# Slot numbers laid over rows by SBUF transfers, one tile's selections on ScalarE, and the last two down-products in plain fp32

**Profiler page.** How to read it: one execution, slowest core, us unless ns; L and a number is a source line. 1 busy time by engine, 2 the same in 40 slices (tenths; PEclk the granted TensorE clock), 3 DMA queues, 4 the chain that set the end, 5 groups by cost and what they waited for, 6 DMA issues and landing times.

```text
span 238.3 us, 3709 instructions
## 1 busy us (share of the span) xinstructions
PE 220.3 (92%) x1208; PEld 154.3 (65%) x1216; DVE 172.0 (72%) x431; ACT 126.9 (53%) x262; POOL 89.2 (37%) x136
## 2 busy tenths in 40 slices
PE   8879998999998779998999998998999999999993
PEld 3346544654565246686788967665888888888861
DVE  2689776662388878795451798888888888888873
ACT  2426557678523452532535675975545455454551
POOL 5235998020849800000680303243533543453000
PEclk9999999999999999999999999999999999999998
DMA  6416769100000000000051000000113112200002
GB/s 224 131 44 182 274 138 368 71 0 0 4 0 0 0 1 3 0 3 0 13 166 46 0 3 1 0 0 0 47 45 88 45 50 68 64 0 0 3 0 88
DMA packets 6152, 12.92 MB, mean 54 GB/s; under 512 B 1139, under 2 KB 2259, under 8 KB 5878
## 3 DMA queue, kind: packets, MB, share of 16 engines
q1 hardware_dynamic: 5302, 11.91, 16.2%
q10 hardware_dynamic: 832, 0.78, 1.1%
HBM read 10.78 MB, written 0.52 MB: 47 GB/s over the span
## 4 chain that ended last, share of the span: by engine, by line
PE 73%; DVE 15%; ACT 5%; issue 3%; DMA 1%; POOL 1%; DVEq 0%; another core or an unknown queue 0%; ACTq 0%; POOLq 0%
PE bank L1979 6%; PE bank L1983 6%; PE bank L1980 6%; PE bank L1342 6%; PE bank L1482 5%; PE bank L1468 5%; PE bank L1423 4%; PE bank L1829 3%; PE bank L2016 3%; PE bank L2013 3%; PE bank L1816 3%; DVE att L746 3%; PE bank L2014 3%; PE bank L1994 3%; DVE smax L599 2%
## 5 line engine op out<-in xcount | busy, mean ns | idle before, releaser
L1280 ACT ACTIVATE arena_d<-bank,bias 128x512 f32<-128x512 f32 x34 | 23.4, 687 | 31.1 <-PE bank L1983 31.1
L935 DVE SCALAR_TENSOR_TENSOR arena_d<-bank,bias,arena_d 128x512 f32<-128x512 f32 x34 | 25.4, 750 | 10.2 <-ACT arena_d L1280 10.1
L599 DVE TENSOR_REDUCE smax<-bank 128x3 f32<-128x462 f32 (+2 forms) x44 | 25.2, 620 | 8.4 <-PE bank L1423 8.3
L1101 ACT ACTIVATE arena_c<-bank 128x512 f32<-128x512 f32 x40 | 22.6, 598 | 10.2 <-PE bank L1482 5.3
L1979 PE MATMUL bank<-arena_b 128*128 128x512 f32 x68 | 27.0, 397 | 0.4 <-DVE arena_d L946 0.4
L1983 PE MATMUL bank<-arena_b 128*128 128x512 f32 x68 | 26.6, 392 | 0.0
L1980 PE MATMUL bank<-arena_b 128*128 128x512 f32 x68 | 26.5, 389 | 0.0
L494 POOL CAST arena_b<-rec 128x512 fp32r<-128x512 f32 x17 | 13.4, 788 | 28.5 <-PE bank L2016 28.5
L946 DVE TENSOR_TENSOR arena_d<-arena_d,bank 128x512 f32<-128x512 f32 x32 | 21.8, 682 | 0.6 <-PE bank L1994 0.3
L1287 ACT CAST arena_a<-arena_d 128x512 fp32r<-128x512 f32 x34 | 20.8, 611 | 2.0 <-DVE arena_d L946 2.0
L953 DVE TENSOR_TENSOR arena_a<-arena_d,arena_a 128x512 fp32r<-128x512 f32 x30 | 21.0, 700 | 0.7 <-ACT arena_a L1287 0.7
(11 more groups left out here) (262 smaller groups left out, 485.2 us busy)
## 6 DMA issues: line engine op xcount, KB each, us to landing
rec<-in_rec SPq DMA_DIRECT2D x17, 257.0 KB, 2.7
arena_d<-in_fc SPq DMA_DIRECT2D x1, 2048.0 KB, 8.8
fc<-in_fc SPq DMA_DIRECT2D x1, 2048.0 KB, 7.7
arena_a<-yhi SPq DMA_DIRECT2D x14, 64.0 KB, 2.0
x<-in_x SPq DMA_DIRECT2D x2, 256.0 KB, 4.3
out<-x SPq DMA_DIRECT2D x2, 256.0 KB, 2.0
arena_a<-ylo SPq DMA_DIRECT2D x7, 64.0 KB, 2.0
pack<-in_pack ACTq DMA_DIRECT2D x1, 382.0 KB, 5.0
```

What stands on the lines that cost most here:

```text
L599: dve.tensor_reduce(dst, src, AX.X, ALU.max).then_inc(Z["max_done"], 1)
L935: dve.scalar_tensor_tensor(to[:, k % 2, :], bank[:, 2 + k % 2, :], bias[:, u % SPLITS, 1:2], sil[:, k % 2, :], ALU.add, ALU.mult).then_inc ...
L1101: act.activation(pT[:, n % RING, :], bank[:, 3 + n % 2, :], ACT.Exp, scale=float(DH) ** -0.5)\
L1280: act.activation(sil[:, k % 2, :], bank[:, k % 2, :], f, bias=bias[:, STEPS[k][0] % SPLITS, 0:1])\
```

**Timings so far.**

- Median of 3 runs: 239.96 us (239.8 to 240.47)
- The profiled execution: 240.11 us, span 238.3 us
- TensorE clock granted: 0.997 of full speed
- Busy: PE, PEld, DVE, ACT, POOL: 220.3, 154.3, 172.0, 126.9, 89.2 us
- Chain that ended last: PE 73%, DVE 15%, ACT 5%, issue 3%, DMA 1%, POOL 1%
- First mixture, slot numbers known to last scatter: about 91.5 to 130.1 us
- Last addition on VectorE, last store issued: 235.17 to 235.86 us, 235.9 us
- Store of a half of the output, from issue to landing: 2.0 us
- A record of 257 KB from memory, from issue to landing: 2.7 us
- ScalarE 128x512 from a bank; one table load: 0.60 to 0.69 us; 1.28 us

**Task.**

```python
# first mixture: xf 1024 x 128, n = 8 experts, k = 128 tokens for each
scores = softmax(xf @ gate_w.T)
vals, idx = top_k(scores.T, k)                 # tokens of each expert
y = layernorm(xf[idx.T]) * ln_w + ln_b
h = gelu(einsum('knd,nfd->knf', y, fc1s) + b1s)
out = (einsum('knf,ndf->knd', h, fc2s) + b2s) * vals.T[..., None]
xf = xf.at[idx.T.reshape(-1)].add(out.reshape(k * n, d))
# second mixture: x 1024 x 128, 32 experts, w_full holds the 8 chosen weights
gate = silu(einsum('th,ehi->eti', x, Wg) + bg)
up = einsum('th,ehi->eti', x, Wu) + bu
down = einsum('eti,eih->eth', gate * up, Wd) + bd
y = x + shared(x) + einsum('te,eth->th', w_full, down)
```

**Modification.** In the first mixture the slot numbers are repeated 16 times per expert on ScalarE (`slots_spread`) and turned as full tiles, so that the turned numbers lie on 128 rows, 16 equal ones for each expert. Transfers on the sync engine then copy 16 rows over 128 rows of a buffer, for one expert each, with a ring of four buffers; VectorE compares 1024 columns at once from SBUF. The selecting matmuls and their constants are gone. The last tile's one-hot matrix of the first group is made on ScalarE, as the rectified 1 - (i - slot)^2. Two of the second group's tiles move ahead of the turned selections on VectorE. At the end, the last two steps (`PLAIN = 2`) have no high and low halves in the down product: the hidden values themselves, in fp32, are the stationary operand, so the sums come out with tokens on the rows in banks of their own. The other sums are turned as before, and the last step's gate, up and additions go in two halves; the output is stored in three parts.

```diff
+PLAIN = 2
+FOLDED = NSTEP - PLAIN
+LAID = 4
+SQUARED = (7,)
 ...
+        def spread_count(e):
+            return laid_count(QUADS - 1 - (e + 1) % 2) + 16 * (e // 2 + 1)
+        def by_token(i):
+            return bank[:, 2 * i // TB * 2, i * P:(i + 1) * P]
 ...
 # sync engine
+            sp.wait_ge(Z["slotT_ready"], 2)
+            for e in range(E0):
+                if e >= 2:
+                    sp.wait_ge(Z["laid%d" % (e % 2)], spread_count(e - 2))
+                if e >= LAID:
+                    sp.wait_ge(Z["pickT_ready"], e - LAID + 1)
+                own = slotT[e * P // E0:(e + 1) * P // E0, None, :]
+                sp.dma_start(slotb[:, e % LAID, :], own.broadcast_to([P // E0, E0, T * P])).then_inc(Z["laid%d" % (e % 2)], 16)
 ...
-            for b in range(B):
-                sp.wait_ge(Z["out_ready"], b + 1)
-                sp.dma_start(out_d[:, b * TB:(b + 1) * TB], out[:, b * TB:(b + 1) * TB]).then_inc(Z["stored"], 16)
+            for n, (t0, t1) in enumerate(((0, TB), (TB, TB + 2), (TB + 2, T))):
+                sp.wait_ge(Z["out_ready"], n + 1)
+                sp.dma_start(out_d[:, t0:t1], out[:, t0:t1]).then_inc(Z["stored"], 16)
 # vector engine
-            def pick_turned(e, b):
-                dve.wait_ge(Z["slotb_psum"], 2 * e + b + 1)
-                dve.tensor_scalar(pickT[:, e, b * S:(b + 1) * S], bank[:, SLOT_BANKS[b], :], const("row"), None, ALU.is_equal)\
+            def pick_turned(e):
+                dve.wait_ge(Z["laid%d" % (e % 2)], spread_count(e))
+                dve.tensor_scalar(pickT[:, e, :], slotb[:, e % LAID, :], const("row"), None, ALU.is_equal)\
                     .then_inc(Z["pickT_ready"], 1)
 ...
             for t in range(T):
-                picks(0, t)
-            pick_turned(0, 0)
-            pick_turned(0, 1)
+                if t not in SQUARED:
+                    picks(0, t)
+            for t in range(*SECOND_PICKS[0]):
+                picks(1, t)
+            pick_turned(0)
             for e in range(E0):
                 if e in (0, E0 // 2 + 1):
                     slot_scores(2 * e // E0)
                 if e + 1 < E0:
-                    pick_turned(e + 1, 0)
-                    pick_turned(e + 1, 1)
+                    pick_turned(e + 1)
                 if e:
                     low_out(e - 1)
-                for t in range(*SECOND_PICKS.get(e, (0, 0))):
-                    picks(1, t)
+                    for t in range(*SECOND_PICKS.get(e, (0, 0))):
+                        picks(1, t)
 ...
+            def last_gated(h):
+                k, cs = NSTEP - 1, slice(h * S // 2, (h + 1) * S // 2)
+                dve.wait_ge(Z["sil_ready"], k + 1 + h)
+                dve.wait_ge(Z["up_psum"], k + 1)
+                dve.scalar_tensor_tensor(gu[:, k % 2, cs], bank[:, 2 + k % 2, cs], bias[:, STEPS[k][0] % SPLITS, 1:2],
+                                         sil[:, k % 2, cs], ALU.add, ALU.mult).then_inc(Z["gu_ready"], 1)
+            def last_weighted(h):
+                k, cs = NSTEP - 1, slice(h * S // 2, (h + 1) * S // 2)
+                n = sum(u > 0 for u, _ in STEPS)
+                dve.wait_ge(Z["upw_psum"], n)
+                dve.wait_ge(Z["gu_ready"], n + h)
+                dve.tensor_tensor(hh[:, k % 2, cs], gu[:, k % 2, cs], bank[:, 5 - k % 2, cs], ALU.mult)\
+                    .then_inc(Z["hh_ready"], 1)
+            def added(n, t0, t1, src, to):
+                dve.wait_ge(Z["outT_psum"], n)
+                return dve.tensor_tensor(out[:, t0:t1, :].rearrange("p t d -> p (t d)"), src,
+                                         to[:, t0:t1, :].rearrange("p t d -> p (t d)"), ALU.add)
-            for k in range(8, NSTEP):
+            for k in range(8, NSTEP - 1):
                 gated(k)
-                low_hidden(k - 1)
+                if k <= FOLDED:
+                    low_hidden(k - 1)
                 weighted(k)
-            low_hidden(NSTEP - 1)
-            for b in range(B):
-                dve.wait_ge(Z["outT_psum"], b + 1)
-                dve.tensor_tensor(out[:, b * TB:(b + 1) * TB, :].rearrange("p t d -> p (t d)"), bank[:, 6 + b, :],
-                                  x3[:, b * TB:(b + 1) * TB, :].rearrange("p t d -> p (t d)"), ALU.add)\
+            for h in range(2):
+                last_gated(h)
+                last_weighted(h)
+            added(1, 0, TB, bank[:, 6, :], x3).then_inc(Z["out_ready"], 1)
+            link(added(2, TB, T, bank[:, 7, :], x3))
+            for h in range(2):
+                added(3 + h, TB + 2 * h, TB + 2 * h + 2, bank[:, 2 * h, h * S // 2:(h + 1) * S // 2], out)\
                     .then_inc(Z["out_ready"], 1)
 # scalar engine
+            def squared(t):
+                for j in range(E0 // 2):
+                    ins = act.activation(pick[:, t, j, :], const("iota"), ACT.Square, scale=-1.0, bias=slot[:, t, j:j + 1])
+                ins.then_inc(Z["picked"], 1)
+            def picks_squared(t):
+                act.wait_ge(Z["picked"], 2 * SQUARED.index(t) + 1)
+                to = pick[:, t, 0:E0 // 2, :].rearrange("p e s -> p (e s)")
+                act.activation(to, f32(to), ACT.Relu, scale=-1.0, bias=onesrow[:, 0:1]).then_inc(Z["picked"], 1)
+            def slots_copied(b):
+                act.wait_ge(Z["slotT_psum"], b + 1)
+                act.copy(slotT[:, b * S:(b + 1) * S], bank[:, 3 + b, :]).then_inc(Z["slotT_ready"], 1)
+            def slots_spread(b):
+                ts = slice(b * TB, (b + 1) * TB)
+                act.copy(screp[:, ts], slot[:, ts, :, None].broadcast_to([P, TB, E0, P // E0])).then_inc(Z["sreps_ready"], 1)
+            act.wait_ge(Z["slot_ready"], 1)
             for b in range(B):
-                act.wait_ge(Z["slotT_psum"], b + 1)
-                if b == 0:
-                    act.wait_ge(Z["cleared"], 2)
-                act.copy(slotT[0:E0, b * S:(b + 1) * S], bank[0:E0, 3 + b, :]).then_inc(Z["slotT_ready"], 1)
+                slots_spread(b)
+            for b in range(B):
+                slots_copied(b)
+            for t in SQUARED:
+                squared(t)
+                picks_squared(t)
 ...
             def result(b):
-                act.wait_ge(Z["down_done"], LAST[b] + 1)
+                act.wait_ge(Z["down_done"], min(LAST[b], FOLDED - 1) + 1)
 ...
-            for k in range(8, NSTEP):
+            for k in range(8, NSTEP - 1):
                 silu(k)
-                high_hidden(k - 1)
+                if k <= FOLDED:
+                    high_hidden(k - 1)
             result(0)
-            high_hidden(NSTEP - 1)
+            for h in range(2):
+                silu_half(NSTEP - 1, h)
             result(1)
 # tensor engine
             def slots_turned(b):
+                pe.wait_ge(Z["sreps_ready"], b + 1)
                 for i in range(TB):
-                    ins = turn(bank[0:E0, 3 + b, i * P:(i + 1) * P], slot[:, b * TB + i, :])
+                    ins = turn(bank[:, 3 + b, i * P:(i + 1) * P], screp[:, b * TB + i].rearrange("p e j -> p (e j)"))
                 ins.then_inc(Z["slotT_psum"], 1)
-            def slots_of(e, b):
-                pe.wait_ge(Z["slotT_ready"], b + 1)
-                pe.wait_ge(Z["esel_ready"], 1)
-                if e:
-                    pe.wait_ge(Z["pickT_ready"], 2 * e + b - 1)
-                pe.matmul(bank[:, SLOT_BANKS[b], :], esel[:, e * P:(e + 1) * P], slotT[:, b * S:(b + 1) * S],
-                          start=True, stop=True).then_inc(Z["slotb_psum"], 1)
 ...
             gather(0, 0, 1)
             slots_turned(1)
-            gather(0, 1, 5)
-            slots_of(0, 0)
-            gather(0, 5, T)
-            slots_of(0, 1)
+            gather(0, 1, T)
             gather_scores(0)
             for e in range(E0 + 2):
 ...
-                if e + 1 < E0:
-                    slots_of(e + 1, 0)
-                    slots_of(e + 1, 1)
 ...
+            def plain_down(k, first):
+                u = STEPS[k][0]
+                for i in range(TB):
+                    if first:
+                        pe.wait_ge(Z["hh_ready"], k + 1)
+                    else:
+                        pe.wait_ge(Z["hh_ready"], k + 1 + 2 * i // TB)
+                    ins = pe.matmul(by_token(i), hh[:, k % 2, i * P:(i + 1) * P], rec[:, u % 3, 2 * P:3 * P],
+                                    start=(first and i % 2 == 0), stop=not first, skip_group_check=True)
+                    if not first and i % 2:
+                        ins.then_inc(Z["outT_psum"], 1)
 ...
             for k in range(8, NSTEP):
+                if k == NSTEP - 1:
+                    pe.wait_ge(Z["hh_ready"], k - 1)
+                    router_weights(k)
                 gate_and_up(k)
-                router_weights(k)
+                if k == NSTEP - 1:
+                    result_turned(0)
+                else:
+                    router_weights(k)
                 down(k - 2)
-            down(NSTEP - 2)
-            result_turned(0)
-            down(NSTEP - 1)
```

(54 more changed lines are left out.)

**After the run.** The kernel now needs 1.4% less time.

The kernel takes 236.67 us (236.52 to 236.84 in four runs) against 239.88 us before: a ratio of 0.9862 (0.9844 to 0.9879), 3.2 us less. The profiled execution spans 234.8 us instead of 238.3.

What follows compares the result with a forecast made beforehand. TensorE was taken to set the pace in both changed stretches, the routed layer and the last four steps with the stores. From 239.96 us, 3.2 and 1.8 us came off, giving 235.0 us, between 233.4 and 237.2.

Steps and rivals of the forecast that it cites:

- the forecast's sum was 5.0: Whole kernel: 3.2 us gained in the routed layer (first mixture) plus 1.8 us at the end, from 239.96 to 235.0 us.
- the 1.8 forecast: Last four steps of the second block with the stores: a shorter chain behind the last hidden values gains 1.8 us.
- its forecast 3.2: First block's routed layer: removed selecting matmuls and bank waits gain 3.8 us, 3.2 after allowing for new waits.
- Faster, forecast at 0.93: Whole kernel: chance 0.93 that the change makes it faster, 0.03 the same, 0.04 slower.
- 1.6 forecast up to there: Routed layer: 0.6 us gained up to the first expert and 1.0 by the first second layer.
- some ten microseconds before the first scatter wants them: Routed layer: transfers between SBUF rows replace slot matmuls and are issued about ten microseconds before the first scatter needs them.
- The forecast's margin of 0.6 us for new waits: Routed layer: new waits for hidden rows and low halves may take some back, lowering 3.8 us to 3.2.
- Its sentence on a slower kernel: Routed layer: ScalarE table reloads (1.28 us twice) and late transfers holding low halves 0.5 us or more give about 241.5 us; slower 0.04.
- the 3.8 that the forecast counted: Routed layer: 0.6 us up to the first expert, 1.0 by the first second layer, 2.2 in later experts.
- not 0.6: Routed layer's start: 0.6 us gained up to the first expert, with the gather ending about 0.5 us sooner.
- a last addition that ends 2.0 us sooner: Kernel's end: the last addition ends near 233.9 us instead of 235.86; 1.8 us was taken as the gain.
- four plain products and then two half additions: Kernel's end: only a plain product (four of 128 columns, 0.89 us) and two half additions follow the last hidden values.

**Why the kernel got faster, but by 3.2 us where the forecast's sum was 5.0.**

The main cause of what was measured: the last steps gave 1.9 us in the traces and 2.0 with their part alone, against the 1.8 forecast, but the first mixture gave only about 1.4 of its forecast 3.2. A transfer of slot numbers takes 4.4 us, the third is issued only when the first has landed, and the selection that waits for the third stands in VectorE's program ahead of expert 0's low half, which TensorE's first scatter needs. That wait costs 1.4 us: with the low half merely moved ahead of it the kernel took 235.32 us instead of 236.67. The measured time lies inside the forecast's range (233.4 to 237.2 us), 1.7 us above its sum of 235.0.

In the two profiled executions the parts add up: of 3.5 us, 1.4 are the first mixture's and 1.9 the end's. The other 0.2 lie ahead of the first selection, whose start moves by up to 0.6 us (91.29 to 91.87) among the runs that have the changed kernel's program up to there; so the table counts from it.

Where the first mixture stood at each point, in us from the first selection on VectorE, worked out from the starts in the timelines and, for the last line, the chains:

| | before | after | low half moved ahead |
|---|---|---|---|
| Expert 0's first layer starts | 6.43 | 6.18 | 6.19 |
| Expert 0's second layer starts | 9.77 | 8.63 | 8.66 |
| First scatter starts | 12.79 | 12.76 | 11.35 |
| Expert 4's first layer starts | 21.70 | 21.16 | 19.72 |
| After the last scatter | 38.66 | 37.27 | 35.79 |

- **Faster, forecast at 0.93, was argued rightly.** In the kernel before, the selecting matmuls did stand in the chain (2.5 us of 100 to 140 us), and the bank that VectorE freed late did hold TensorE: by the first second layer 1.14 us are gained, of 1.6 forecast up to there. Nearly all of it is lost again by the first scatter (12.79 and 12.76); the 1.4 us that remain come behind it.
- **The step that failed is the new transfers.** The forecast said they are issued some ten microseconds before the first scatter wants them, and gave them no price. Ten microseconds is true of the first (94.22 us, scatter at 104.05). But the scatter waits for the low half of expert 0, and in VectorE's program that stands behind the turned selection of expert 2, so behind the third transfer, issued at 98.65 us and landed at 102.96. The low half's own input had been written by 101.44 us. The forecast's margin of 0.6 us for new waits was meant for this place and was less than half of the 1.4 us. Its sentence on a slower kernel did name late transfers holding the low half; it put 0.5 us or more on every expert, where one wait of 1.4 us came at the first. From the fourth selection on VectorE does not wait for a transfer.
- **Why 4.4 us.** The nearest row of the kernel before was a record of 257 KB from memory, 2.7 us. With a quarter of the bytes (256 of 1024 slot numbers laid, so that the kernel leaves out the scatter of the others) a transfer took 2.3 us. By these two sizes 192 KB cost 2.1 us, about 94 GB/s, over a fixed part of about 1.6 us; the trace of the changed kernel shows 97 GB/s while the DMA engines were 91% busy. With the 16 source rows eight apart instead of side by side, and the bytes and the transfers' targets unchanged, a transfer took 2.9 us at 198 GB/s, 99% busy, and the kernel 235.32 us. So neither the bytes nor reading each row eight times is the limit, but how the source lies in SBUF; and engines that were 91% busy could move twice as much. The Trainium skill, page "SBUF — State Buffer", section "Door 1: The DMA port swizzle", says that a transfer's rate goes with the number of SBUF's 16 ports that its partitions reach, about 27.2 GB/s each. For 16 neighbouring partitions the same section of the Trainium skill has four ports and 109 GB/s. Rows eight apart reach eight ports by its formula, which makes 218 GB/s, as an estimate from the same section of the Trainium skill. The two measured rates, 97 and 198, agree with it in ratio and lie about a tenth below. That it is the ports, and nothing else that goes with the distance of the rows, no run took apart.
- **The selecting matmuls were over-counted.** With the low half moved ahead, and so the wait gone, the first mixture gains 2.9 us (38.66 to 35.79), not the 3.8 that the forecast counted before it took off 0.6 for new waits. In the last four experts the chain booked 1.4 us on the selecting matmuls; without them the stretch from expert 4's first layer to the end is only 0.9 us shorter. What comes next takes the place: the first scatter matmul behind a first layer stands in the chain for longer than the 0.23 us of those that follow it. Chain of waits before (L1808 is the selecting matmul, L1839 and L1840 are the scatter), then after (L1914 and L1915 are the scatter), at the same expert:

```profile
121.66 0.43 PE bank L1808 x2
122.09 0.23 PE bank L1839
```

```profile
120.28 0.45 PE bank L1914
120.73 0.23 PE bank L1915
```

  Two selecting matmuls took 0.43 us and the scatter's first 0.23; now the scatter's first takes 0.45. The pair was worth 0.21 us there, half of what stood beside its name. The trace of the kernel before had this price in it, at the last expert, which has no selecting matmuls behind its first layer:

```profile
124.93 0.45 PE bank L1839
125.37 0.23 PE bank L1840
```

  The scatter's weight load (0.19 us, against 0.10 for a selecting matmul's) may be what shows there, but no run took it apart.
- **The start.** Expert 0's first layer came 0.25 us sooner, not 0.6. A part of the difference is a wait: ScalarE has two spreading copies, two copies of turned numbers, four squares (1.28 us) and the rectifying pass (0.72 us) to do in a row, the last selection is ready at 96.1 us, and TensorE's weight load idles 0.24 us for it. The forecast's way to a slower kernel had ScalarE reload tables around the squares; in the changed kernel no table is loaded between 90 and 129 us.
- **The end.** The forecast had a last addition that ends 2.0 us sooner, and took 1.8. Counted from the last but one step's gate products it ends 1.83 us sooner and the span 1.90, and with this part alone the kernel took 237.96 us against 239.97. What the forecast removed is gone: high half, low half, three products, ScalarE's copy and four turns no longer stand in the chain behind the last hidden values. What it put in their place, four plain products and then two half additions, is not the path that came. VectorE first makes the two whole additions of the turned sums, the products run beside them, and the half additions follow. The end of the chain after, from the last hidden values (L1024):

```profile
229.96 0.42 DVE arena_d L1024
230.38 1.28 DVE x L1030 x2
231.66 0.02 issue
231.68 0.42 DVE x L1030
```

  The forecast had no term for these 1.28 us. Its own terms, 0.89 us of products and some 0.7 us of half additions behind hidden values that end at 231.78 us before, add up to about 233.4 us, and it wrote 233.9; so that the size came out is partly luck. The first of the whole additions had its input by 228.8 us, but stands behind the last hidden values in VectorE's program; another place for it was not tried.

**What to carry to other kernels.**

When a transfer takes over from an engine, give it a price of its own and follow each consumer in program order: here an instruction that waited for a late transfer held an instruction behind it that did not need the transfer, and exchanging the two was worth 1.4 us. Look at which earlier landing a transfer's issue waits for. When a transfer within SBUF reads few rows, try them apart (rows eight apart took 2.9 us instead of 4.4). Price a removed matmul by the gap between its neighbours, best at a place where the trace before already lacks it, and not by the time that the chain books on it.

**What the runs showed of the hardware that had not been expected.**

- A transfer of 256 KB between SBUF rows took 4.4 us with its 16 source rows side by side and 2.9 us with them eight apart. The DMA engines were 91% busy at 97 GB/s in the one and 99% at 198 GB/s in the other, so a high busy share did not mean that no more could be moved.
- VectorE's comparison of 1024 bf16 columns in SBUF with a number per row, written as fp32r, took 0.75 us seven times and 1.36 us the eighth (two of 512 fp32 columns from banks took 1.41 us before), so VectorE's own work in this layer shrank as well. What that alone was worth no run shows.
- With four transfers issued together they land one behind the other (98.7, by 100.6 and by 101.5 us for the first three), and the first is not slowed; from 98 to 100 us they moved 203 GB/s together. How the DMA engines share their time among them was not taken further.
